# Gated delta stage of an eight-core tower: another order of projections, joins and inverses

**Profiler page.** How to read it: one execution, slowest core, us unless ns; L and a number is a source line. 1 busy time by engine, 2 the same in 40 slices (tenths; PEclk the granted TensorE clock), 3 DMA queues, 4 the chain that set the end, 5 groups by cost and what they waited for, 6 DMA issues and landing times. The chain is left out here.

```text
span 625.6 us, 8546 instructions; the slowest of 8 cores (618.7 to 625.6 us)
## 1 busy us (share of the span) xinstructions
PE 500.3 (80%) x3314; PEld 371.5 (59%) x3314; DVE 326.5 (52%) x685; ACT 255.6 (41%) x414; POOL 190.6 (30%) x122
## 2 busy tenths in 40 slices
PE   7637792888498959789829878687699999998977
PEld 4312230245376747768718757566478888897842
DVE  0875753227777687586282333562745434542430
ACT  1424558450268845363313313114545545531032
POOL 3483753963306120010010010253844451101410
PEclk7756765569569979789878889987889999999999
DMA  4685000000330557403200002004439213000000
GB/s 117 200 193 185 2 2 0 1 2 0 90 94 1 74 72 207 70 1 47 27 1 3 1 0 93 1 1 134 149 98 334 79 39 73 1 1 0 1 1 34
DMA packets 29481, 37.92 MB, mean 61 GB/s; under 512 B 14023, under 2 KB 20466, under 8 KB 28930
## 3 DMA queue, kind: packets, MB, share of 16 engines
q1 hardware_dynamic: 29074, 36.80, 22.3%
q10 hardware_dynamic: 368, 0.59, 0.3%
HBM read 32.49 MB, written 4.46 MB: 59 GB/s over the span
## 5 line engine op out<-in xcount | busy, mean ns | idle before, releaser
L1175 POOL TENSOR_TENSOR ro<-osum,minus_half 128x8 f32<-128x8 f32 x4 | 8.4, 2111 | 158.9 <-DVE osum L1622 158.9
L682 DVE TENSOR_REDUCE maxima<-scores 128x2 f32<-128x1024 f32 x32 | 37.7, 1219 | 32.6 <-PE scores L734 32.6
L623 ACT ACTIVATE probs<-scoresT 128x512 f32<-128x512 f32 x64 | 34.9, 595 | 44.5 <-PE scoresT L759 43.0
L759 PE MATMUL scoresT<-qstack,kstack 49*128 49x512 f32 x64 | 28.5, 670 | 29.4 <-ACT probs L623 19.7
L2308 DVE SCALAR_TENSOR_TENSOR pre<-m_ups,b,up 128x512 f32<-128x512 f32 (+1 forms) x27 | 20.1, 746 | 47.4 <-ACT up L2219 47.1
L759 PEld LDWEIGHTS scoresT<-qstack,kstack 49*128 49x128 f32 x64 | 12.3, 267 | 47.6 <-ACT probs L623 29.3
L2219 ACT ACTIVATE up<-m_ups,b 128x512 f32<-128x512 f32 (+1 forms) x27 | 18.5, 685 | 52.2 <-PE m_ups L2382 52.2
L1959 PE MATMUL g_front<-wproj,hT 128*128 128x256 f32 x64 | 19.7, 476 | 18.3 <-issue 16.8
L1213 ACT ACTIVATE qkvg<-g_front 128x512 f32<-128x512 f32 x32 | 18.8, 596 | 32.3 <-DVE O L1630 19.6
L2376 PE MATMUL m_ups<-m_XT_hi,vg_hi 128*128 128x512 f32 (+1 forms) x60 | 26.0, 434 | 7.4 <-DVE pre L2308 6.5
L734 PE MATMUL scores<-kstack,qstack 48*128 48x512 f32 x64 | 22.2, 669 | 10.1 <-DVE maxima L682 4.6
(11 more groups left out here) (383 smaller groups left out, 1405.4 us busy)
## 6 DMA issues: line engine op xcount, KB each, us to landing
qkvg<-in_w SPq DMA_DIRECT2D x9, 704.0 KB, 7.4
late<-g_blocks SPq DMA_DIRECT2D x32, 128.0 KB, 4.9
w<-in_w2a SPq DMA_DIRECT2D x9, 256.0 KB
staged<-qk_hi SPq DMA_DIRECT2D x8, 256.0 KB, 5.0
room<-in_fwd SPq DMA_DIRECT2D x1, 2048.0 KB, 10.8
inv<-in_inv SPq DMA_DIRECT2D x1, 2048.0 KB, 15.8
staged<-qk_lo SPq DMA_DIRECT2D x4, 256.0 KB, 5.2
room<-in_Wk SPq DMA_DIRECT2D x1, 1024.0 KB, 13.3
```

What stands on the lines that cost most here:

```text
L623: act.activation(probs[:, n % RING, i, :], scoresT[:, i % 2, :], ACT.Exp, scale=0.25)\
L682: dve.tensor_reduce(maxima[:, t, 2 * p:2 * p + 2], scores[:, 2 * (u % 2):2 * (u % 2) + 2, :], AXX, ALU.max).then_inc(score_free, 1)
L759: pe.matmul(scoresT[:, i % 2, :], kstack[rows, p, t * P:(t + 1) * P], qstack[rows, p, :], start=True, stop=True).then_inc(scoreT_full, 1)
```

**Old kernel.**

| quantity | value |
| --- | --- |
| median of 2 runs | 630.53 us (628.75 to 632.3) |
| the profiled execution's own time | 627.45 us |
| span of its slowest core (core 3), in which all rows are counted | 625.6 us |
| spans of the 8 cores | 618.7 to 625.6 us |
| mean granted TensorE clock, by core | 0.843 to 0.861 |
| busy in the span: TensorE, VectorE, ScalarE, GpSimd | 80%, 52%, 41%, 30% |
| the delta stage in the trace of core 3 | begins at about 163 us |
| 163 to 336 us: TensorE, VectorE, ScalarE busy | 134.78, 118.02, 83.52 of 173 us |
| 178 to 221 us: TensorE busy | 41.29 of 43 us, granted clock 0.95 |
| 221 to 282 us: TensorE busy | 48.38 of 61 us, granted clock 0.86 |
| 282 to 336 us: TensorE busy | 39.15 of 54 us, granted clock 0.87 |

**Task.**

```python
def gated_delta_net(h, Wq, Wk, Wv, Wb, Wa, A_log, dt_bias, Wg, o_norm_w, Wo):
    q = l2norm(silu(h @ Wq).reshape(b, s, H, DK))      # H = 8, DK = DV = 128
    k = l2norm(silu(h @ Wk).reshape(b, s, H, DK))
    v = silu(h @ Wv).reshape(b, s, H, DV)
    beta = sigmoid(h @ Wb)
    alpha = exp(-exp(A_log) * softplus(h @ Wa + dt_bias))
    def step(Sst, (q_t, k_t, v_t, a_t, b_t)):
        Sst = Sst * a_t[..., None, None]
        kv = einsum('bhd,bhde->bhe', k_t, Sst)
        delta = (v_t - kv) * b_t[..., None]
        Sst = Sst + einsum('bhd,bhe->bhde', k_t, delta)
        return Sst, einsum('bhd,bhde->bhe', q_t, Sst) * DK ** -0.5
    _, o = scan(step, 0, ...)
    o = rms_norm(o) * o_norm_w * silu((h @ Wg).reshape(b, s, H, DV))
    return o.reshape(b, s, H * DV) @ Wo
# around it:
x = x + gated_delta_net(rms_norm(x), ...)
y = x + square(relu(rms_norm(x) @ W_fc)) @ W_proj
```

**Change tried.** On TensorE the projections of V for tiles 0 and 1 and of G for tile 0 move: V for tile 0 runs ahead of the first join of tile 0, and halves of the G projection of tile 0 and of the V projection of tile 1 stand between the join levels. The key transposes and decays of tile 2 move ahead of the first join, and its key products behind the first `deltas(0)`. The G projection of tile 1 is spread between the joins of tile 1. The order of the banks and of ScalarE's and VectorE's calls is rewritten to match. VectorE now cuts the low parts of the V and G weights before `solve(0)`; `solve(2)` is split in two around `decayed_products(3)`; `solve(3)` starts right after `outputs(1)`, before the squares of tile 1 are summed and before `squared_hidden(0)`. The eight transfers that read the blocks back become one, the gate polynomial uses one fused operation for each term, and the mask `below` is loaded from HBM instead of computed on GpSimd. In each loop turn ScalarE calls `mid_turned` before `square_output`.

```diff
             for t in range(2):
                 yield from keys(t)
-            yield from pair("qT", 2)
-            yield ("a16", 0)
-            yield from pair("kT", 2)
-            yield ("b16", 0)
-            yield from pair("decay", 2)
-            yield ("a32", 0)
+            for name in ("qT", "kT", "decay"):
+                yield from pair(name, 2)
+            for name in ("a16", "b16", "a32", "b32", "a64"):
+                yield (name, 0)
+            yield from pair("qT", last)
+            yield ("b64", 0)
             yield from products(2)
+            yield ("a16", 1)
+            yield from pair("PW", 0)
+            yield ("b16", 1)
+            yield from pair("kT", last)
+            yield ("a32", 1)
+            yield from pair("decay", last)
             for name in ("b32", "a64", "b64"):
-                yield (name, 0)
-            for name in ("a16", "b16"):
                 yield (name, 1)
-            yield from pair("PW", 0)
-            yield ("a32", 1)
-            yield from pair("qT", last)
-            yield ("b32", 1)
-            yield ("a64", 1)
-            yield from pair("kT", last)
-            yield from pair("decay", last)
-            yield ("b64", 1)
             yield from products(last)
             for t in range(1, NT):
...
                     sp.wait_ge(solved, t)
-                for b in range(B16):
-                    sp.dma_start(across[sixteen(b), :, :, :], blocks[t, b, :, :, :].partition_broadcast(N16))\
-                      .then_inc(blocks_in, 16)
+                sp.dma_start(across[:, :, :, :].rearrange("p n h i -> p (n h i)"),
+                             blocks[t].rearrange("b n h i -> b (n h i)").unsqueeze(1)
+                             .broadcast_to([B16, N16, N16 * GH * N16])).then_inc(blocks_in, 16)
 
             store_blocks(0)
...
+            pool.memset(T64[:, :, :], 0.0)
+            pool.memset(Z[:, :, :], 0.0)
+            pool.tensor_copy(eye4[:, :].rearrange("p (h e) -> p h e", h=HG),
+                             ident[:, :].unsqueeze(1).broadcast_to([P, HG, P])).then_inc(mask_done, 1)
             pool.wait_ge(ln_asked, 1)
             pool.tensor_tensor(rs[:, :, :], var[:, :, :], minus_half[:, 0:2, 0:NT], ALU.pow).then_inc(ln_done, 1)
-            pool.memset(Y[:, :, :, :], 0.0)
-            pool.memset(T64[:, :, :], 0.0)
-            pool.memset(Z[:, :, :], 0.0).then_inc(zeros_done, 1)
-            pool.tensor_copy(eye4[:, :].rearrange("p (h e) -> p h e", h=HG),
-                             ident[:, :].unsqueeze(1).broadcast_to([P, HG, P])).then_inc(mask_done, 1)
             pool.wait_ge(weights_in, IN)
-            pool.tensor_tensor(below_f[:, :], ident[:, :], upto[:, :], ALU.subtract).then_inc(mask_done, 1)
-            pool.wait_ge(mask_done, 2)
-            pool.tensor_scalar(below[:, :], below_f[:, :], 2.0 ** 14, None, ALU.mult).then_inc(mask_done, 1)
+            pool.tensor_copy(below[:, :], below_f).then_inc(mask_done, 1)
             pool.wait_ge(opb_done, 1)
             key_root(0)
             key_root(1)
+            pool.memset(Y[:, :, :, :], 0.0).then_inc(zeros_done, 1)
             pool.tensor_tensor(root_b[:, :, :], opb[:, :, :], minus_half[:, :, :], ALU.pow).then_inc(root_b_done, 1)
             key_root(2)
             key_root(3)
...
@@ -1368,44 +1363,44 @@
             cut_weights(V_)
             key(1)
             turn("qT", 0)
-            query(1)
             act.preload_act_table_set("exp_and_others")
+            turn("kT", 0)
             stb[1].wait_full(act, "cum")
             act.activation(eg[:, :, :, :], stateb[:, 1, 0:3 * NT * GH].rearrange("p (a t h) -> p a t h", a=3, t=NT), ACT.Exp)\
                .then_inc(stb[1].free, 1)
             act.wait_ge(stb[1].free, 1)
             act.sem_inc(eg_done, 1)
-            turn("kT", 0)
             decay(0)
+            cut_weights(G_)
+            query(1)
             key(2)
             turn("qT", 1)
-            query(2)
             turn("kT", 1)
             decay(1)
-            cut_weights(G_)
+            query(2)
             key(3)
             turn("qT", 2)
-            query(3)
-            level_a16(0)
             turn("kT", 2)
             decay(2)
+            query(3)
+            values(0)
+            level_a16(0)
+            gates(0)
             level_a32(0)
             level_b32(0)
-            values(0)
             level_a64(0)
-            gates(0)
+            turn("qT", 3)
             level_b64(0)
 
             deltas(0)
+            values(1)
             level_a16(1)
+            square_output(0)
+            turn("kT", 3)
             level_a32(1)
-            turn("qT", 3)
+            decay(3)
             level_b32(1)
-            square_output(0)
-            values(1)
             level_a64(1)
-            turn("kT", 3)
-            decay(3)
             level_b64(1)
             gates(1)
...
@@ -1419,8 +1414,8 @@
                     level_b32(t + 1)
                     values(t + 1)
                     level_a64(t + 1)
+                mid_turned(t - 1)
                 square_output(t)
-                mid_turned(t - 1)
                 hidden(t - 1)
                 if t < last:
                     level_b64(t + 1)
...
-                after(dve.tensor_scalar(g[:, :, :], t3[:, :, :], 1.0 / 17, 1.0 / 15, ALU.mult, ALU.add))
-                for n in (13, 11, 9, 7, 5, 3, 1):
-                    after(dve.tensor_tensor(g[:, :, :], g[:, :, :], t3[:, :, :], ALU.mult))
-                    after(dve.tensor_scalar(g[:, :, :], g[:, :, :], 1.0 / n, None, ALU.add))
-                after(dve.tensor_tensor(g[:, :, :], g[:, :, :], t2[:, :, :], ALU.mult))
+                after(dve.tensor_scalar(g[:, :, :], t3[:, :, :], 1.0 / 17, None, ALU.mult))
+                for n in (15, 13, 11, 9, 7, 5, 3):
+                    after(dve.scalar_tensor_tensor(out=g[:, :, :], in0=g[:, :, :], scalar=1.0 / n, in1=t3[:, :, :],
+                                                   op0=ALU.add, op1=ALU.mult))
+                after(dve.scalar_tensor_tensor(out=g[:, :, :], in0=g[:, :, :], scalar=1.0, in1=t2[:, :, :],
+                                               op0=ALU.add, op1=ALU.mult))
                 after(dve.scalar_tensor_tensor(out=g[:, :, :], in0=g[:, :, :], scalar=2.0, in1=t1[:, :, :],
...
                 dve.sem_inc(mp_done, 1)
 
-            def solve(t):
+            def start_solving(t):
                 if t == 0:
                     dve.wait_ge(masks_in, 3 * 16)
                 inv(dve, dve.tensor_copy(Y16[:, :, :], unit[:, :].unsqueeze(1).broadcast_to([P, GH, N16])))
-                dve.wait_ge(blocks_in, (t + 1) * B16 * 16)
-                for n in range(N16 - 1):
+                dve.wait_ge(blocks_in, (t + 1) * 16)
+
+            def solve(t, first=0, end=N16 - 1):
+                if first == 0:
+                    start_solving(t)
+                for n in range(first, end):
                     right = slice(n + 1, N16)
                     shape = [P, GH, N16 - 1 - n]
                     inv(dve, dve.tensor_tensor(step[:, :, right], across[:, n, :, right],
                                                Y16[:, :, n:n + 1].broadcast_to(shape), ALU.mult))
                     ins = dve.tensor_tensor(Y16[:, :, right], Y16[:, :, right], step[:, :, right], ALU.subtract)
                     inv(dve, ins)
-                dve.sem_inc(solved, 1)
+                if end == N16 - 1:
+                    dve.sem_inc(solved, 1)
 
             def spread_blocks(t):
...
-            for j in range(NT):
-                ins = dve.tensor_scalar(Xn[:, j, :], resid[:, j, :], mean[:, j:j + 1], rs[:, 0, j:j + 1],
-                                        ALU.subtract, ALU.mult)
-            after(ins)
             reduce_square(K_, 0)
             decay_rates(0)
             reduce_square(Q_, 0)
             scale_keys(0)
             reduce_square(K_, 1)
-            reduce_square(Q_, 1)
             scale_keys(1)
             dve.wait_ge(eg_done, 1)
             after(dve.tensor_scalar(minus_eg[:, :, :], eg[:, 0, :, :], -1.0, None, ALU.mult))
+            decay_rates(1)
+            for j in range(NT):
+                ins = dve.tensor_scalar(Xn[:, j, :], resid[:, j, :], mean[:, j:j + 1], rs[:, 0, j:j + 1],
+                                        ALU.subtract, ALU.mult)
+            after(ins)
             decayed_products(0)
-            decay_rates(1)
             decayed_keys(0)
+            cut_rest(dve, V_, 3)
+            reduce_square(Q_, 1)
             reduce_square(K_, 2)
+            cut_rest(dve, G_, 4)
+            scale_keys(2)
+            decay_rates(2)
+            decayed_products(1)
+            decayed_keys(1)
             reduce_square(Q_, 2)
-            scale_keys(2)
-            decayed_products(1)
-            decay_rates(2)
             solve(0)
             spread_blocks(0)
             reduce_square(K_, 3)
-            cut_rest(dve, V_, 3)
+            reduce_square(Q_, 3)
```

(124 more changed lines are left out.)

**Outcome.** Faster: a run takes 3.5% less time than it did.

The changed kernel takes 609.14 us (median of 11 runs); beside it the kernel before took 630.6 us (10 runs). The ratio is 0.9653, with a 95% interval of 0.963 to 0.9677, so 21.5 us are gone. The forecast was 613.5 us. Whatever the kernel, in some executions the cores of one die show a lower clock and the time is longer; such executions are in the medians (three of the 11, one of the 10), but in no ratio, and rows and stretches are read in cores that they spare.

The account below looks back on a forecast made before the run. The prediction took no engine as full: TensorE waits for chains of small operations, above all VectorE's inverses. Gains of 10 us (last inverse) and 10 us (second deltas), less 3, sum to 17 us, so 613.5 us, range 605 to 625.

Parts of the forecast that it names:

- The last inverse in VectorE's idle stretch: First loop turn: solving it before the squared hidden halves starts the down product near 318 instead of 328.25, gaining 10 us.
- has no other slack to lose it in: Loop after the last inverse: claimed no other slack there could lose the 10 us gained by moving that inverse.
- The way to the second deltas: Ahead of the loop: joins with fillers take 14 us, 7 less; deltas of tile 1 come about 10 us sooner.
- a later first inverse: VectorE ahead of the first inverse: weight cuts and a decayed-keys product, plus sooner key transposes, set at 3 us against.
- the single transfer: Block rows read back: changes little, like polynomial and mask, running beside a TensorE full from 178 to 221 us.
- The slower side: First inverse ends 5 us later, third awaits late key products, reads collide with weight transfers; gains eaten, about 632 us.

**Why the prediction held the time, and where it was wrong.**

The forecast was 613.5 us and the kernel takes 609.1, but two of its three terms did not come out as put, and a large one was missing.

**Main cause.** The gain lies in three reorderings inside the loop turns; what the change does ahead of them nets out to nothing. With these alone on the kernel before, it took 608.05 us (ratio 0.9659); the full change has 0.9653. The path from the second deltas to the last down product, 128.9 us in core 3, fell to 107.2 us with them (106.5 in the full change). Added one after the other they share this out: 7.0 us from the last inverse's place, 8.3 us from summing the squared outputs ahead of squaring the hidden halves, 3.7 us from emptying the turned middle rows before squaring the outputs, and about 2.7 us, less sure than the rest, that come only with both of the last two.

**The last inverse in VectorE's idle stretch: forecast 10 us, measured 6.6.** The mechanism was right: VectorE idled 9.39 us ahead of the squared hidden halves, and the 8.2 us of solving went there. The term was mis-sized, because the bank's release hung on more than the inverse. Behind it stood the sums, a root on GpSimd and the gates; with the inverse alone moved, VectorE's gating of the outputs waited 1.53 us for the root, the down product still waited 4.0 us, and the ratio was 0.9895. The 10 us that the forecast saw ahead of the down product are there in the changed kernel, but they need the sums' new place too (its wait fell from 11.32 to 1.13 us).

**The loop after the inverse "has no other slack to lose it in": wrong, this was the missing term.** The diff moved two calls in every turn, and the forecast gave them no price. The rows had it: waits of 1.85, 1.85 and 2.62 us ahead of the hidden products, of 4.03 us ahead of the second down product, and both groups running long behind these waits (5.17 to 5.44 us instead of 3.81, and 5.6 to 6.8 instead of 3.69). On top of the inverse these two moves are worth 14.9 us by the ratios (0.9895 to 0.9659), more than the inverse itself.

**The way to the second deltas: forecast 10 us sooner, less 3 for a later first inverse; measured 2.6 us later.** The 3 us were about right: counted from the gate product, TensorE's first work of the stage on the gates, the first join starts 2.5 us later in core 3. The fillers did fill (the 6.44 us wait ahead of the first join is gone), but three things ate this. The first two are waits in a chain: TensorE stood for 5.76 us in the middle of a projection of V, which put off the first deltas; and the key products of tile 2 now come behind those deltas, so the blocks for the third inverse were asked for at 266.4 us, not at 253.1. The third is the single transfer, which the forecast called a change of little effect. SyncE's timeline of the changed kernel and VectorE's first solving steps (core 3):

```profile
...
227.83 0.65 SPq L1142 DMA_DIRECT2D late<-g_blocks  x1
...
266.41 0.62 SPq L1142 DMA_DIRECT2D late<-g_blocks  x1
...
242.82 0.28 DVE L1552 TENSOR_TENSOR step<-late,Y 128x120 f32<-128x120 f32 x1 [7.05 <-DMA late<-g_blocks]
...
277.88 0.28 DVE L1552 TENSOR_TENSOR step<-late,Y 128x120 f32<-128x120 f32 x1 [5.31 <-DMA late<-g_blocks]
...
```

From the request to the first step are 15.0 and 11.5 us. In the kernel before the second and third inverse stood 18.6 and 21.3 us behind their requests, so the read was hidden; the new order is ready for the second inverse 9 us sooner and for the third 1.4 us sooner (from the gate product), and asks for the reads 1.7 and 13.7 us later. With eight transfers in the changed kernel the ratio was 0.9591 instead of 0.9653, about 3.9 us less (604.5 us). With one transfer in the kernel before the ratio was 1.0024, no change: the forecast's argument was true of the old order and not of the new one. So the part of the change ahead of the loop, transfers aside, is worth about 3.5 us of the slowest core's time (604.5 against 608.05 with the loop alone), half of the 7 forecast, and the transfer took it back. The cores differ here: with eight transfers the second deltas stand 106 to 109 us behind the gate product in six cores, where the kernel before has 115 to 116, but 112 and 115 us in cores 0 and 1, and core 0 was the slowest. In six cores of that execution, then, the forecast's 7 us were there (6 to 10).

**The slower side.** The forecast's way to 632 us, a later first inverse, late key products and colliding reads, did occur in part: it cancelled one of the two gains, not both.

That the total came out within 5 us is luck: an overcount of about 10 us (3.4 in the inverse, and nearly all of the 7 net in the way to the second deltas, as the whole change is no faster than the loop's part alone) stood against an unseen term of 15.

What stays open: whether the stall of 5.76 us in the projection is TensorE waiting for its instructions (below) was not tried by a run. As the stall, too, is shorter with eight transfers, the 3.9 us are not split between it and the inverses' waits.

**What to carry to other kernels.**

Price every moved call in a diff, above all small swaps in a loop body: list each wait of the limiting engine per turn, however short, and ask for each which call of which engine ends it; here two small swaps were worth twice the headline move, once that move was made. When an order makes a consumer earlier, check that the request of its data gets earlier too; a slow transfer is free only while something else is later. Before merging transfers, look at the outermost dimension of both sides, and after merging at the DMA share: fewer issues are no gain where the read is awaited and half of the engines stand still.

**What the runs showed of the hardware.**

A short wait can cost more than itself. In the kernel before, TensorE idled 1.85 us ahead of the hidden products of the first and second turn, and they then took 5.44 and 5.17 us instead of 3.81, with a granted clock of 0.76 over the second turn's stretch, 354.7 to 361.7 us (the full clock is 2.4 GHz, the lower level 1.2):

```profile
354.70:361.70 7.00, 5.17 (x33) 5.09 (x34) 0.69 (x1) 2.27 (x4) 0.00 (x0) 0.76 0.00 0
```

With the wait at 0.77 us the granted clock was 1.00 and the time 3.81 us. But removing one of two waits of a turn only moved the drop: with the 1.85 us gone and 4.0 us left, the later products took 6.58 us instead of 5.29. The Trainium skill, "TensorE: Matmul & The Clock Gate", section "What's actually happening", says that the gate follows how busy the engine has recently been; these rows agree, 3.81 against 5.44 us behind the shorter and the longer idle time. But the wait just ahead does not settle it. With inverse and sums moved, the second turn's hidden products took 5.44 us behind 1.85 us of idle time in core 3 and 3.81 us behind the same 1.85 us in core 1 (second view below). In the third turn of the kernel before they took 3.81 us behind 2.62 us, and in the changed kernel the last ones took 5.43 us behind 0.52 us, after 3.60 us of idle time a little earlier (third view):

```profile
...
391.31 3.81 PE L1948 MATMUL g_front<-MT,wfc 128*128 128x128 f32 x32 [2.62 <-issue]
...
```

```profile
...
341.26 3.81 PE L1949 MATMUL g_front<-MT,wfc 128*128 128x128 f32 x32 [1.85 <-issue]
...
```

```profile
...
390.22 0.41 PE L1755 MATMUL g_front<-ident,X 128*128 128x128 f32 x2 [3.60 <-DVEq L1641]
391.15 5.43 PE L1952 MATMUL g_front<-MT,wfc 128*128 128x128 f32 x32 [0.52 <-issue]
...
```

TensorE can stop in the middle of an accumulation group with nothing to wait for. In the changed kernel all eight cores show 4.7 to 6.1 us of idle time, released by nothing that the trace shows, between two weight loads of one half of a V projection. In core 3 it fills this stretch:

```profile
238.40:244.20 5.80, 0.13 (x1) 0.00 (x0) 1.24 (x5) 0.22 (x1) 0.00 (x0) 0.72 1.02 222
```

The DMA engines are full there (share 1.02) with the block rows and three weight transfers of 1 MB each, and one packet of a queue of instructions lands between 241 and 244 us. With the block rows read in eight transfers the stall is 2.0 to 3.1 us in seven cores and absent in the eighth; with the loop reorderings alone it is in no core. That the engine ran out of instructions, whose packet stood behind the data, fits all of this, but is argued and not shown.
